# A two-layer graph attention kernel on one Trainium2 core: copies and exponentials moved to ScalarE ahead of its evacuation, one of two spilled lists folded into the other, and longer lags in the first edge pass

### Which function is being tuned?

```python
h = relu(layernorm(x))
x1 = x + gat0(h)          # 8 heads of 256 channels, mean over the heads, + bias
h1 = relu(layernorm(x1))
out = x1 + gat1(h1)       # 4 heads of 64 channels, positional logits, residual: + h1

def gat1(feat):
    ft = (feat[:, :-16] @ W).reshape(N, 4, 64)
    e = leaky_relu((s_src + p_src)[src] + (s_dst + p_dst)[dst], 0.2)
    ex = exp(e - segment_max(e, dst)[dst])
    a = ex / segment_sum(ex, dst)[dst]
    return segment_sum(ft[src] * a[:, :, None], dst).reshape(N, 256) + feat
```

### What was edited?

In edge pass 1 ScalarE, not TensorE, copies the gathered rows to the low banks; this copy and the small exponential of a half now stand ahead of the evacuation of the half before, which is a function of its own (`take_sum`). One list, `ulist`, takes the place of `xlist` and `hlist`: edge pass 0 spills x1 into it by SyncE, and POOL then adds the h1 rows to it in DRAM by an accumulating DMA, one for each half; edge pass 1 loads and adds that one list. In edge pass 0 the transpose of h1 (`turn1`) comes two columns late in place of one and behind `multiply(i, k, 0)`, `multiply1` stands behind `multiply(i, k, 2)`, ScalarE's steps are in another order, the scatters of POOL come three columns late in place of two, and the weights of a half are taken before the half begins. For this some lists are wider by 7 or 14 columns.

```diff
@@ -275,6 +275,7 @@
             v.memset(T.low_pad[:, LW:], LOW)
             v.memset(T.low_own[:, LW:], LOW)
+            v.memset(T.keep[:, LW:], 0.0)
             v.wait_ge(constants, 8)
             v.tensor_copy(pos_f[:, :], pos_i[:, :])
...
@@ -1287,15 +1288,12 @@
                     at, cols = slice(b * HALF, (b + 1) * HALF), bass.ds((2 * i + b) * HALF, HALF)
                     after(sp, placed, i, K, HALF * (b + 1), mark["sp"])
-                    sp.dma_start(xlist[:, cols, :], fx[:, at, F1:F1 + IN]).then_inc(x_spilled[b], 16)
-                    after(sp, normed, i, K, HALF * (b + 1), mark["sp"])
-                    sp.dma_start(hlist[:, cols, :], h1[:, at, :]).then_inc(h_spilled[b], 16)
+                    sp.dma_start(ulist[:, cols, :], fx[:, at, F1:F1 + IN]).then_inc(x_spilled[b], 16)
                     after(sp, rowed, i, K, HALF * (b + 1), mark["sp"])
                     sp.dma_start(flist[:, cols, :], fx[:, at, 0:IN]).then_inc(f_spilled[b], 16)
             for b in range(2):
                 held(sp, f_spilled[b], 16 * trips, mark["sp"])
-                held(sp, h_spilled[b], 16 * trips, mark["sp"])
                 held(sp, x_spilled[b], 16 * trips, mark["sp"])
...
@@ -1356,10 +1354,16 @@
                 pool.tensor_copy(T.logits1[:, bass.ds((2 * i + b) * HALF, HALF), :], fx[:, b * HALF:(b + 1) * HALF, IN:F1]).then_inc(logits_kept, 1)
+            def add_normed(i, b):
+                after(pool, x_spilled[b], i, 16, 16, mark["pool"])
+                pool.dma_start(ulist[:, bass.ds((2 * i + b) * HALF, HALF), :], h1[:, b * HALF:(b + 1) * HALF, :],
+                               accum_op=ALU.add).then_inc(h_added[b], 16)
+
             def scatter_late(i, k):
                 scatter(i, k)
                 if k % HALF == HALF - 1:
                     keep_logits(i, k // HALF)
+                    add_normed(i, k // HALF)
             def body(i):
...
@@ -1368,10 +1372,10 @@
                     keep_head(i, k)
                     gather(i + 1, k)
-                    ago(i, k, 2, scatter_late)
+                    ago(i, k, 3, scatter_late)
             looped(nc, pool, trips, body)
             end = end_of(pool)
-            for k in (K - 2, K - 1):
+            for k in range(K - 3, K):
                 scatter_late(end, k)
             for k in range(2):
...
@@ -1438,15 +1442,16 @@
             def body(i):
                 for k in range(K):
                     multiply(i, k, 0)
-                    ago(i, k, 2, multiply1)
+                    ago(i, k, 2, turn1)
                     multiply(i, k, 1)
                     turn(i, k + 1) if k < K - 1 else turn(i + 1, 0)
                     multiply(i, k, 2)
+                    ago(i, k, 2, multiply1)
                     multiply(i, k, 3)
-                    ago(i, k, 1, turn1)
             turn(0, 0)
             looped(nc, te, trips, body)
             end = end_of(te)
+            turn1(end, K - 2)
             multiply1(end, K - 2)
             turn1(end, K - 1)
             multiply1(end, K - 1)
...
@@ -1519,22 +1524,23 @@
             def body(i):
                 for k in range(K):
                     weigh(i, k)
+                    ago(i, k, 2, copy_turned)
                     ago(i, k, 1, root)
-                    ago(i, k, 2, take_rows)
                     part(i, k + 1) if k < K - 1 else part(i + 1, 0)
                     ago(i, k, 1, norm)
-                    ago(i, k, 1, copy_turned)
+                    ago(i, k, 2, take_rows)
             part(0, 0)
             looped(nc, act, trips, body)
             end = end_of(act)
+            copy_turned(end, K - 2)
             root(end, K - 1)
+            norm(end, K - 1)
             take_rows(end, K - 2)
-            norm(end, K - 1)
             copy_turned(end, K - 1)
             take_rows(end, K - 1)
 
             for b in range(2):
-                held(act, h_spilled[b], 16 * trips, mark["act"])
+                held(act, h_added[b], 16 * trips, mark["act"])
             held(act, moments, K * trips + 1, mark["act"])
             act.activation(LN.std[:, :, 0], LN.mv[:, :, 1], ACT.Sqrt, bias=T.eps[:, 0:1]).then_inc(rooted, 1)
             held(act, scaled, K * trips + 1, mark["act"])
...
@@ -1609,8 +1615,6 @@
                 for k in range(K):
-                    if k % HALF == 0:
-                        take_weights(i, k // HALF)
                     w = wts[:, k // HALF, k % HALF, :]
                     mine = out[:, k % 2, :]
...
@@ -1639,6 +1643,10 @@
                     head(4)
                     ago(i, k, 1, shift)
+                    if k == HALF - 1:
+                        take_weights(i, 1)
+                    if k == K - 1:
+                        take_weights(i + 1, 0)
                     v.drain()
                     head(5)
...
@@ -1646,6 +1654,7 @@
                         head(h)
                     v.drain()
+            take_weights(0, 0)
             differ(0, 0)
             lower(0, 0)
...
@@ -1878,25 +1885,37 @@
             act.wait_ge(cleared, 1)
             trips = trips_of(act)
 
+            def take_sum(i, b):
+                at = slice(b * HALF, (b + 1) * HALF)
+                after(act, added, i, 2, b + 1, mark["act"])
+                after(act, scattered[b], i, 16 * HALF, 0, mark["act"])
+                act.activation(out[:, at, :].rearrange("p c f -> p (c f)"), high_banks[:, 0:IN * HALF],
+                               ACT.Copy).then_inc(summed, 1)
+
             def half(i, b):
                 at = slice(b * HALF, (b + 1) * HALF)
+                after(act, gathered[b], i, 16 * HALF, 16 * HALF, mark["act"])
+                after(act, timed, i, 2, b, mark["act"])
+                act.activation(low_banks[:, 0:IN * HALF].rearrange("p (c f) -> p c f", f=IN), rows[:, at, 0:IN],
+                               ACT.Copy).then_inc(rowed, 1)
                 after(act, maxed, i, 2, b + 1, mark["act"])
                 act.activation(exps[:, :, :, :], args[:, :, :, :], ACT.Exp).then_inc(exped, 1)
 
+                if b:
+                    take_sum(i, 0)
+                elif not (isinstance(i, int) and i == 0):
+                    take_sum(i - 1, 1)
                 after(act, summed, i, 2, b, mark["act"])
                 act.activation(by_cols_and_head(high_banks, HALF + 1), over_head(args[:, 2, :, :]),
                                ACT.Exp).then_inc(factored, 1)
                 after(act, inverted, i, 2, b + 1, mark["act"])
                 act.activation(by_cols_and_head(low_banks, HALF), over_head(inv[:, :, :]), ACT.Copy).then_inc(spread, 1)
-                after(act, added, i, 2, b + 1, mark["act"])
-                after(act, scattered[b], i, 16 * HALF, 0, mark["act"])
-                act.activation(out[:, at, :].rearrange("p c f -> p (c f)"), high_banks[:, 0:IN * HALF],
-                               ACT.Copy).then_inc(summed, 1)
 
             def body(i):
                 half(i, 0)
                 half(i, 1)
             looped(nc, act, trips, body)
+            take_sum(act.value_load(T.trips[0:1, 1:2], min_val=1, max_val=limit - 1), 1)
             held(act, maxed, 2 * trips + 1, mark["act"])
             act.activation(scale[:, :, :, :], scale_args[:, :, :, :], ACT.Exp).then_inc(exped, 1)
 
...
@@ -1907,14 +1926,9 @@
 
             def half(i, b):
                 at = slice(b * HALF, (b + 1) * HALF)
-                after(te, gathered[b], i, 16 * HALF, 16 * HALF, mark["pe"])
-
-                after(te, timed, i, 2, b, mark["pe"])
-                add(low_banks, rows[:, at, 0:IN], start=True, stop=True).then_inc(rowed, 1)
-                after(te, xh_in[b], i, 32, 32, mark["pe"])
+                after(te, u_in[b], i, 16, 16, mark["pe"])
                 after(te, scanned, i, 2, b + 1, mark["pe"])
-                add(high_banks, xs[:, at, :], start=True, stop=False)
-                add(high_banks, hs[:, at, :], start=False, stop=False)
+                add(high_banks, us[:, at, :], start=True, stop=False)
                 after(te, selfed, i, 2, b + 1, mark["pe"])
                 add(high_banks, self_part[:, :, :], start=False, stop=False)
                 after(te, timed, i, 2, b + 1, mark["pe"])
...
@@ -2147,7 +2160,7 @@
         T.start = sb("list_start", [P, S.LW + 1])
         T.low_start = sb("list_low_start", [P, S.LW + EDGE_COLS])
-        T.keep = sb("list_keep", [P, S.LW])
+        T.keep = sb("list_keep", [P, S.LW + EDGE_COLS // 2])
         T.low_pad = sb("list_low_pad", [P, S.LW + EDGE_COLS])
         T.own = sb("list_own", [P, S.LW])
```

More of the change, by code:

```diff
@@ L436, in _ @@
             v.tensor_scalar(T.low_start[:, 0:LW], T.start[:, 0:LW], LOW, None, ALU.mult)
-            v.tensor_scalar(T.keep[:, :], T.start[:, 0:LW], -1.0, 1.0, ALU.mult, ALU.add)
+            v.tensor_scalar(T.keep[:, 0:LW], T.start[:, 0:LW], -1.0, 1.0, ALU.mult, ALU.add)
             v.tensor_scalar(T.low_pad[:, 0:LW], valid[:, :], -LOW, LOW, ALU.mult, ALU.add)
@@ L1187, in __init__, with edge_pass0 @@
```

(25 more changed lines are left out.)

### Where does the old version spend its time?

One profiled execution on the slowest core, in us unless ns is written; L12 is line 12 of the kernel. 1 busy time (PEld: TensorE's weight loads), 2 busy tenths in 40 slices (PEclk: granted clock), 3 DMA queues, 4 the chain that ended last, 5 costly groups with the idle time before them and its releaser, 6 DMA issues. The chain is left out here.

```text
span 3664.2 us, 57056 instructions
## 1 busy us (share of the span) xinstructions
PE 2851.3 (78%) x12183; PEld 2082.1 (57%) x12183; DVE 2646.3 (72%) x7393; ACT 1442.0 (39%) x3809; POOL 1987.1 (54%) x2013
## 2 busy tenths in 40 slices
PE   0099999688888109999999999999999366666674
PEld 0078888566667007777777777777777133333332
DVE  7777777799999267777777777777777465656564
ACT  0078888588888003333333333333333112121211
POOL 0055553577777526555555565555555355555554
PEclk9999999899999559999999999999999688788887
DMA  1189998688888114433443344433444354545553
GB/s 58 50 327 353 354 354 309 231 299 300 299 301 284 43 53 123 130 124 112 130 130 127 108 130 132 130 107 127 131 131 112 132 195 165 191 171 183 180 175 85
DMA packets 257110, 648.13 MB, mean 177 GB/s; under 512 B 53181, under 2 KB 161184, under 8 KB 246153
## 3 DMA queue, kind: packets, MB, share of 16 engines
q1 hardware_dynamic: 177848, 475.20, 35.6%
q0 software_dynamic: 79056, 170.82, 16.1%
HBM read 304.87 MB, written 366.47 MB: 183 GB/s over the span
## 5 line engine op out<-in xcount | busy, mean ns | idle before, releaser
L910 PE MATMUL psum<-r,n_hT 128*128 128x272 f32 (+1 forms) x3128 | 857.1, 397 | 56.6 <-ACT n_hT L870 56.6
L1620 DVE SCALAR_TENSOR_TENSOR e_out<-psum,e_wts,e_out 128x256 f32<-128x256 f32 x1372 | 661.1, 482 | 174.3 <-PE psum L1416 62.4
L1416 PE MATMUL psum<-w_high,e_high 128*128 128x512 f32 x1568 | 689.4, 440 | 4.3 <-issue 2.9
L910 PEld LDWEIGHTS psum<-r,n_hT 128*128 128x128 f32 x3128 | 535.9, 191 | 150.7 <-ACT n_hT L870 93.8
L1416 PE MATMUL psum<-w_high,e_low 128*128 128x512 f32 x1568 | 619.1, 395 | 0.0
L1416 PE MATMUL psum<-w_low,e_high 128*128 128x512 f32 x1568 | 618.2, 394 | 0.0
L1337 POOL DMA_INDIRECT heads<-e_fx,e_heads_at x196 | 216.0, 1102 | 392.7 <-DVE e_fx L1591 361.9
L846 POOL TENSOR_TENSOR n_h_base<-n_x,bias_b 128x1280 f32<-128x1280 f32 (+1 forms) x79 | 226.9, 2875 | 295.0 <-DMA hx<-n_h_base 206.3
L1850 POOL DMA_INDIRECT out_dram<-e_out,e_outs x196 | 195.2, 996 | 278.1 <-ACT e_out L1893 226.8
L1815 PE MATMUL psum<-e_xs,ident 128*128 128x512 f32 x224 | 152.5, 849 | 235.4 <-DVE e_acc L2050 235.4
L1416 PEld LDWEIGHTS psum<-w_high,e_low 128*128 128x128 f32 x1568 | 295.0, 188 | 68.5
(11 more groups left out here) (437 smaller groups left out, 5085.6 us busy)
## 6 DMA issues: line engine op xcount, KB each, us to landing
hx<-n_h_base SPq DMA_DIRECT2D x78, 1280.0 KB, 5.7
f<-n_out SPq DMA_DIRECT2D x78, 660.0 KB, 6.2
n_x<-in_x_dram SPq DMA_DIRECT2D x78, 640.0 KB, 4.5
n_x<-hx SPq DMA_DIRECT2D x78, 640.0 KB, 5.1
out_dram<-n_base SPq DMA_DIRECT2D x78, 640.0 KB
xlist<-e_fx SPq DMA_DIRECT2D x28, 896.0 KB, 4.0
hlist<-e_h SPq DMA_DIRECT2D x28, 896.0 KB, 4.6
flist<-e_fx SPq DMA_DIRECT2D x28, 896.0 KB, 4.3
```

The costliest lines, as they stand in the source:

```text
L910: mm = nc.tensor.matmul(s.bank(n), s.hT[:, n % TURNS, k, :], s.R[:, k, :], start=k == 0, stop=k == KC - 1)
L1416: mm = nc.tensor.matmul(T.psum[:, u, :], d[:, k % 2, c, :], w[:, c, u * BANK:(u + 1) * BANK], start=c == 0 and n == 0, stop=c == KC - 1 an ...
L1620: mm = v.scalar_tensor_tensor(out=mine, in0=T.psum[:, h // PER, (h % PER) * S.C0:(h % PER + 1) * S.C0], scalar=w[:, h:h + 1], in1=mine, op ...
```

### How fast was the old version?

| | kernel before |
|---|---|
| median of three runs | 3668.69 us |
| the profiled execution's own time | 3665.95 us |
| span of the profile | 3664.2 us |
| mean granted TensorE clock | 0.925 |
| TensorE matmul busy | 2851.3 us (78%) |
| VectorE busy | 2646.3 us (72%) |
| POOL busy | 1987.1 us (54%) |
| ScalarE busy | 1442.0 us (39%) |
| DMA | 648.13 MB, 177 GB/s |

### Faster or slower?

| | kernel before | kernel after |
|---|---|---|
| median | 3668.44 us (3667.47 to 3671.95, four runs) | 3501.26 us (3500.30 to 3502.53, four runs) |
| the profiled execution's own time | 3665.95 us | 3502.53 us |
| span of the profile | 3664.2 us | 3500.8 us |
| edge pass 1, mean time from scan to scan | 25.86 us | 20.43 us |
| edge pass 0, a steady batch of 14 columns (one column) | 104.25 us (7.45) | 102.88 us (7.35) |

A forecast was written before the change was run, and what follows sets the result against it. The prediction took a chain of handoffs to bound edge pass 1 and TensorE to bound edge pass 0; 3669 - 160 - 40 = 3469 us, predicted as 3470 us, range 3400 to 3560.

The forecast's parts named there:

- the removed addition of h: Edge pass 1: dropping TensorE's addition of h takes 3.0 us off the chain of each half.
- That the two links add up: Edge pass 1: a half falls by 3.0 and 2.7 us, from 25.3 to 19.6 us.
- Rows copied by ScalarE and the new order: Edge pass 1: handoffs between TensorE's end and the scan take 3.8 us in place of 6.5, 2.7 us less a half.
- Edge pass 1 at 5.7 us a half: Edge pass 1: each half gets 5.7 us shorter, which over 28 halves gives 160 us.
- The rival of the prediction, all three additions at the lower clock: Edge pass 1: idle TensorE keeps the lower clock, half about 25.6 us; with pass 0 gathers held up, about 3700 us; slower 0.05.
- Edge pass 0, 40 us counted of 55: Edge pass 0: the longer lag hides TensorE's 0.28 us wait per column, 55 us over 196 columns, 40 counted.
- VectorE's ordered heads may hold some: Edge pass 0: VectorE's ordered heads may keep part of the 55 us, so only 40 us were counted.
- POOL and the accumulating transfers: Edge pass 0: POOL waits 198 us in 108 columns, so 28 accumulating transfers should fit; their landing time was left open.
- The sum: Whole kernel: 3669 us less 160 us in edge pass 1 and 40 us in edge pass 0, 3469 us.

### Why was the prediction right, and where two of its terms were mis-sized?

**Direction, time and range.** Forecast: 3470 us, between 3400 and 3560. Measured: 3501.3 us, 167 us faster. The main cause is that edge pass 1 is one chain of handoffs between three engines and the change shortens two of its links: the time from scan to scan fell from 25.86 to 20.43 us, 146 us over 27 intervals. One link is the removed addition of h, 3.01 us. The other is the stretch from ScalarE's evacuation to the next scan, which fell from 6.61 to 3.80 us (3.8 was forecast), since the multiply and the sums of VectorE now run while TensorE still adds.

**That the two links add up: right.** With only the new order and the rows on ScalarE, both lists still added, the scans stood 23.83 us apart and the kernel took 3613.2 us; against the 20.43 us of the kernel after, the h addition that is back is 3.0 us a half, and 0.4 us is a slower first addition.

**Rows copied by ScalarE and the new order: priced as one, 2.7 us a half, and right as one, 2.8 measured.** With the rows copied by TensorE again the kernel took 3574.5 us and evacuation to scan 6.55 us; with the evacuation ahead of the copies again it took 3594.3 us and 7.8 us. Each of the two alone leaves that stretch where it was, 6.6 us, or makes it longer; only together they make it 3.80.

**Edge pass 1 at 5.7 us a half: 5.43 measured, 146 us for 160.** Six of these 14 us are a matter of counting: 28 halves have 27 intervals between their scans. As for the size, the two links gave 5.82 us. The missing 0.4 us went to the first addition, which grew from 5.26 to 5.66 us in the mean and which the prediction held constant. (The prediction read one half of 25.3 us with a first addition of 4.73; the intervals before the change lie between 25.04 and 26.78 us.) TensorE stands idle for 8.6 us before it and then runs at the lower of its two clock levels: its load instructions stand 0.85 us apart in the first addition of the kernel after and 0.43 us in the second:

```profile
3208.83 0.34 PEld L1823 LDWEIGHTS psum<-e_us,ident 128*128 128x128 f32 x1 [0.52 <-issue]
3209.68 0.34 PEld L1823 LDWEIGHTS psum<-e_us,ident 128*128 128x128 f32 x1 [0.52 <-issue]
...
3212.27 0.19 PEld L1823 LDWEIGHTS psum<-e_self_part,ident 128*128 128x128 f32 x1 [0.24 <-issue]
3212.70 0.19 PEld L1823 LDWEIGHTS psum<-e_self_part,ident 128*128 128x128 f32 x1 [0.24 <-issue]
```

The granted clock of the stretch from 2950 to 3400 us fell from 0.83 to 0.75. With twelve dummy multiplications ahead of it the row of the same addition has 3.17 us in place of 5.87. The page "TensorE: Matmul & The Clock Gate" of the Trainium skill says in its part 1 on the clock gate that "the default state is throttled, and activity releases the throttle"; the trace agrees, 3.17 us behind the dummies against 5.87 us behind 8.58 us without work.

**The rival of the prediction, all three additions at the lower clock: did not occur.** Its condition was that a longer idle time keeps the clock down. The second addition took 3.0 us to the start of the third, as at the full clock before. Nor did the idle time get much longer: 8.4 us before the change, 8.6 after, since the whole half became shorter. Where it did, with ScalarE's evacuation put first again and TensorE idle for 12.6 us in each half, the first addition took 5.15 us and the second still 3.0.

**Edge pass 0, 40 us counted of 55: 21 measured; this step failed.** The prediction took TensorE's wait for the normed row, 0.28 us a column, as time that goes away with the wait. The timeline of the kernel before shows two waits that end almost together:

```profile
2013.82 0.41 DVE L1573 TENSOR_TENSOR e_low<-psum,e_high 128x256 fp32r<-128x256 f32 x1
...
2014.40 0.44 PE L1425 MATMUL psum<-ident,e_h 128*128 128x128 f32 x2 [0.39 <-ACT e_h L1502]
...
2014.59 0.48 PE L1416 MATMUL psum<-w_high,e_high 128*128 128x512 f32 x1
```

TensorE waits for the normed row until 2014.40, but its next product needs VectorE's low part, which ends at 2014.23. Without the first wait the second one stays. The change takes away only what lay between the end of the low part and the product: 0.36 us in this column, 0.24 in the mean of those from 1900 to 2700 us, and 0.13 in the kernel after. The mean column went from 7.45 to 7.35 us; the commonest length went from 7.36 to 7.19, but the column that now takes the weights of the second half grew from 7.4 to 7.8. In the kernel after the product follows the low part directly:

```profile
2012.81 0.41 DVE L1579 TENSOR_TENSOR e_low<-psum,e_high 128x256 fp32r<-128x256 f32 x1
...
2013.35 0.49 PE L1420 MATMUL psum<-w_high,e_high 128*128 128x512 f32 x1
```

The column is a loop: first product, ScalarE's weighing, VectorE's heads up to the low part, first product. With the low part moved ahead by two heads on VectorE, and nothing else, the kernel took 3454.5 us, 47 us less than after the change. So this loop of three engines set the pace, and TensorE's share of busy time, over nine tenths, did not mean that its work alone did; the prediction's remark that VectorE's ordered heads may hold some was the right doubt and was priced too low.

**POOL and the accumulating transfers: right.** They land in 7.4 us in the median, where a plain spill of the same size takes 4.0 us; POOL still waits 167 us for placed rows in the 800 us from 1900 to 2700 us, and no engine's wait for them shows in that stretch.

**The sum.** Of the 200 us forecast 163 came in the spans: 14 us less in edge pass 1, 19 us less in edge pass 0, and 4 us lost between the passes. What the last is was not tried. In the tail of edge pass 0 VectorE idles 5.2 us ahead of a reciprocal whose input ScalarE had long written, where it idled 0.7 us before; and POOL, which now issues its last accumulating transfer there, starts its next gather 4.3 us behind its copy of the logits, where it was 0.4 us before.

### What carries over to other kernels?

Where engines hand work round in a loop, write down one lap with the start of each step, and price a change by the steps that stand on it: a removed step counts in full, and a move to an idle engine counts only if nothing that the next step needs still comes late. Before counting a wait as gained, look what else the same engine would have waited for at that moment and when that ended; the gain is the distance between the two. TensorE, idle in each lap, began its next work at the lower clock here, so price its first instructions from their own rows, over several laps, and not from the steady ones.

### What did the runs show of the hardware that was not expected?

The first addition of a half is always the same eight matmul instructions. At the full clock it takes 3.1 us, from its start to that of the next; behind an idle TensorE it took 5.15 to 6.04 us in the mean of a kernel. The length of the idle time does not decide how much: 5.15 us came behind 12.6 us of idle time (evacuation first), 5.66 us (the kernel after) and 6.04 us (the new order with both lists kept) behind 8.6, and in the kernel before it went from 4.46 to 6.11 us from half to half, each time behind 8.4 us. What decides it is not shown. Here 0.4 us of the 5.82 that the change took from a half came back in it.

On the kernel after, six dummy multiplications in each half made the time 25 us shorter in spite of a wait that they brought with them.
